# Both heads' score weights made together, FFN product between the q and k projections, output projection ahead of the norms

### What does this kernel compute?

```python
xn = layernorm(x)
q, k, v = heads(xn @ Wq.T), heads(xn @ Wk.T), heads(xn @ Wv.T)
q = q / max(norm(q, axis=-1))          # one maximum for each batch and head
k = k / max(norm(k, axis=-1))
kv = cumsum(k[..., :, None] * v[..., None, :], axis=2)
num = cumsum(v, axis=2) + einsum('bhnd,bhnde->bhne', q, kv)
den = arange(1, n + 1) + einsum('bhnd,bhnd->bhn', q, cumsum(k, axis=2))
s = (num / den[..., None]) as (b, n, h * d) @ Wo.T + bo
g = silu((silu(xn @ wg.T) * (xn @ wu.T)) @ wd.T)
out = x + s * g
```

### Which lines change?

In each step VectorE makes the weights of both heads one after the other, right behind the scores; ScalarE and GpSimd split both heads' weights there too. TensorE computes the FFN product between the projection of q and that of k, and the output projection directly before the norms; the spread of the norms follows the states directly. ScalarE takes the silu before the square of k. On VectorE `mix` moves ahead of the values and `ln_statistics` ahead of the norms. The prologue is ordered to match.

```diff
@@ GpSimd, step u @@
                     split_weights(u, 0)
+                    split_weights(u, 1)
                     if t == 0 and not last:
                         ln_rstd_of(b + 1)
                     if t == 0 and not first:
                         scale_gate(b - 1)
-                    split_weights(u, 1)
                     if u + 2 < PAIRS:
                         invert_norms(u + 2)
@@ TensorE, step u @@
                     if more:
-                        project_qk(n)
-                    if first and t == 0:
-                        scale_of_columns()
-                        pe.wait_ge(col_step, 1)
-                        sum_values(0, 1)
+                        project_q(n)

                     pe.wait_ge(weights_ready, 2 * u + 2)
...
                         ffn_up(b, t // 2 - 1)
                     if t == 7:
                         ffn_down(b)
+
+                    if more:
+                        project_k(n)
+                    if first and t == 0:
+                        scale_of_columns()
+                        pe.wait_ge(col_step, 1)
+                        sum_values(0, 1)
+                    if first and t == 2:
+                        pe.wait_ge(wo_hi_ready, 1)
+                        pe.wait_ge(wo_lo_ready, 1)
+                    if not (first and t < 2):
+                        project_out(u - 2)
...
                     states(u, half, pair, NP * b + (4 if t < 4 else 8))

-                    if first and t == 2:
-                        pe.wait_ge(wo_hi_ready, 1)
-                        pe.wait_ge(wo_lo_ready, 1)
-                    if not (first and t < 2):
-                        project_out(u - 2)
                     if more:
                         spread_norms(n)
@@ ScalarE, step u @@
                     if more:
                         square_q(n)
-                        square_k(n)
-                    copy_weights(u, 1)
-                    if first and t == 0:
-                        copy_sums(0, 1)
                     if t in (1, 3, 5):
                         silu_hidden(b, t // 2)
                     if t == 7:
...
                         act.activation(gate[:, :], b_f, ACT.Silu).then_inc(gate_ready, 1)
+                    if more:
+                        square_k(n)
+                    if first and t == 0:
+                        copy_sums(0, 1)
                     if more:
                         scale_q(n)
...
                         copy_weights(u + 1, 0)
+                        copy_weights(u + 1, 1)
@@ VectorE, step u @@
                         normalise(u - 1)
-                    make_weights(u, 1)
+                    if t == 2 and not first:
+                        mix(b - 1)
...
+                    if t in (5, 7) and b + 2 < NB:
+                        ln_statistics(b + 2, range(t - 5, t - 3))
...
-                    if t == 2 and not first:
-                        mix(b - 1)
...
                     if more:
                         norms_of_heads(n)
-                    if t in (5, 7) and b + 2 < NB:
-                        ln_statistics(b + 2, range(t - 5, t - 3))
                     if u + 1 < PAIRS:
                         make_weights(u + 1, 0)
+                        make_weights(u + 1, 1)
```

More of the change, by code:

```diff
@@ L608, in ffn_weights, with project_q @@
                 pe.wait_ge(ffn_lo_ready, count)
-            def project_qk(n):
+            def project_q(n):
                 t = n % NP
@@ L616, in project_qk, with project_k @@
                 split_product(q_bank(n), tile(wq_p, t), x_of(n // NP)).then_inc(q_ps, 1)
-                if n == 1:
-                    norms(0)
+            def project_k(n):
+                t = n % NP
                 if n in (0, 4):
@@ L787, in _ @@
             x_turned(0)
-            project_qk(0)
+            project_q(0)
+            project_k(0)
             spread_scale(1)
@@ L794, in _ @@
             pe.wait_ge(wv_scaled, 1)
-            project_qk(1)
+            project_q(1)
+            norms(0)
+            project_k(1)
             spread_norms(0)
@@ L1050, in _ @@
             copy_weights(0, 0)
+            copy_weights(0, 1)
             def body(b, first, last):
@@ L1382, in _ @@
             make_weights(0, 0)
+            make_weights(0, 1)
             def body(b, first, last):
```

### Where does the old version spend its time?

One profiled execution on the slowest core, in us unless ns is written; L12 is line 12 of the kernel. 1 busy time (PEld: TensorE's weight loads), 2 busy tenths in 40 slices (PEclk: granted clock), 3 DMA queues, 4 the chain that ended last, 5 costly groups with the idle time before them and its releaser, 6 DMA issues.

```text
span 1043.1 us, 38504 instructions
## 1 busy us (share of the span) xinstructions
PE 938.2 (90%) x15063; PEld 583.5 (56%) x15063; DVE 823.7 (79%) x1949; ACT 733.4 (70%) x1348; POOL 634.4 (61%) x668
## 2 busy tenths in 40 slices
PE   4789899998989999899999999999899999989985
PEld 1356565565655555565655655656555555656553
DVE  6878878878788888888778787788788878887772
ACT  5667777767767777676777777677677777777762
POOL 7456656565565565666565665665666665665663
PEclk8899999999999999999999999999999999999997
DMA  4143453533435253353534434344342544334441
GB/s 134 24 79 61 65 99 55 106 62 71 92 64 101 59 97 67 68 93 63 101 61 86 80 64 100 60 97 67 70 93 61 100 64 96 68 67 88 65 84 43
DMA packets 288820, 80.20 MB, mean 77 GB/s; under 512 B 262016, under 2 KB 288256, under 8 KB 288640
## 3 DMA queue, kind: packets, MB, share of 16 engines
q1 hardware_dynamic: 288640, 77.73, 39.7%
HBM read 11.08 MB, written 4.19 MB: 15 GB/s over the span
## 4 chain that ended last, share of the span: by engine, by line
issue 31%; POOL 26%; PE 14%; SPq 11%; DVE 11%; DMA 4%; ACT 3%; POOLq 0%; DVEq 0%
POOL w_lo L457 13%; POOL hid_lo L468 4%; DMA oT_lo<-o_lo 4%; POOL norm_inv L450 3%; POOL o_lo L463 3%; SPq L386 2%; SPq L369 2%; DVE q_lo L1200 2%; ACT k_hi L938 2%; SPq L383 2%; SPq L363 2%; PE b_s L584 2%; SPq L361 2%; POOL gate_up L483 1%; SPq L376 1%
## 5 line engine op out<-in xcount | busy, mean ns | idle before, releaser
L457 POOL TENSOR_TENSOR w_lo<-weights,w_hi 128x512 f16<-128x512 f32 x256 | 296.7, 1159 | 148.9 <-ACT w_hi L951 148.8
L938 ACT ACTIVATE k_hi<-b_k,norm_inv 128x512 f16<-128x512 f32 x127 | 87.2, 687 | 156.5 <-POOL norm_inv L450 156.5
L1165 DVE SCALAR_TENSOR_TENSOR weights<-b_s,causal 128x512 f32<-128x512 f32 x256 | 175.2, 685 | 26.5 <-PE b_s L667 24.7
L450 POOL TENSOR_TENSOR norm_inv<-norm_prod,minus_half 128x1 f32<-128x1 f32 x128 | 69.3, 541 | 203.9 <-DVE norm_prod L1194 200.9
L951 ACT ACTIVATE w_hi<-weights 128x512 f16<-128x512 f32 x256 | 159.6, 624 | 6.4 <-DVE weights L1165 4.6
L463 POOL TENSOR_TENSOR o_lo<-o,o_hi 128x512 f16<-128x512 f32 x127 | 146.9, 1157 | 2.1 <-ACT o_hi L964 2.1
L1205 DVE SCALAR_TENSOR_TENSOR k_lo<-b_k,norm_inv,k_hi 128x512 f16<-128x512 f32 x127 | 95.4, 751 | 66.7 <-ACT k_hi L938 66.7
L693 PE MATMUL b_o<-v_hi,w_hi 128*128 128x66 f16 x1024 | 114.7, 194 | 2.4 <-POOL w_lo L457 2.3
L693 PE MATMUL b_o<-v_lo,w_hi 128*128 128x66 f16 x1024 | 113.7, 193 | 0.0
L693 PE MATMUL b_o<-v_hi,w_lo 128*128 128x66 f16 x1024 | 113.0, 193 | 0.0
L944 ACT ACTIVATE v_hi<-b_s 128x512 f16<-128x512 f32 x128 | 76.3, 596 | 39.4 <-PE b_s L586 39.2
(11 more groups left out here) (255 smaller groups left out, 2938.3 us busy)
## 6 DMA issues: line engine op xcount, KB each, us to landing
x_in<-X SPq DMA_DIRECT2D x16, 256.0 KB
x_res<-X SPq DMA_DIRECT2D x16, 256.0 KB, 3.2
out<-out_sb SPq DMA_DIRECT2D x16, 256.0 KB, 2.7
k_tok<-k_hi SPq DMA_TRANSPOSE x128, 2.3
k_tok<-k_lo SPq DMA_TRANSPOSE x128, 2.4
oT_hi<-o_hi SPq DMA_TRANSPOSE x127, 3.1
oT_lo<-o_lo SPq DMA_TRANSPOSE x127, 2.4
wv<-WvT SPq DMA_DIRECT2D x1, 512.0 KB, 3.8
```

The costliest lines, as they stand in the source:

```text
L450: pool.tensor_tensor(norm_inv[:, :], norm_prod[:, :], minus_half[:, 0:1], ALU.pow)\
L457: pool.tensor_tensor(w_lo[:, h], weights[:, h], w_hi[:, h], ALU.subtract).then_inc(w_lo_ready[h], 1)
L938: act.activation(k_hi[:, n % 2], k_bank(n), ACT.Copy, scale=norm_inv[:, 0:1]).then_inc(k_hi_ready, 1)
L1165: dve.scalar_tensor_tensor(out=weights[:, h], in0=b_s_both[:, h].rearrange("p (c q) -> p c q", c=C), scalar=W_SCALE, in1=causal_all, op0=A ...
```

### How fast was the old version?

| | before |
|---|---|
| median of 3 executions | 1044.87 us (1043.01 to 1045.35) |
| the profiled execution's own time | 1044.85 us |
| its span in the profile | 1043.1 us |
| TensorE matmul (PE) busy | 938.2 us, 90% |
| TensorE weight load (PEld) busy | 583.5 us, 56% |
| VectorE (DVE) busy | 823.7 us, 79% |
| ScalarE (ACT) busy | 733.4 us, 70% |
| GpSimd (POOL) busy | 634.4 us, 61% |
| DMA, share of 16 engines, queue q1 | 39.7% |

### Faster or slower?

Change in run time: +8.5%.

The changed kernel took 1133.12 us (1130.91 to 1134.65), against 1043.94 us of the kernel before (four executions, 1041.46 to 1045.35): a ratio of 1.0855, 95% interval 1.0826 to 1.0885. It is 89 us slower. The profiled execution took 1130.91 us, its span is 1129.2 us; the granted TensorE clock is the same (0.987, 0.986 before).

What follows compares the result with a forecast made beforehand. The prediction took TensorE to bound the kernel, busy for 938.2 us of the 1043.1 us span. Its terms, -26 - 10 + 18 = -18 us, were rounded to -15, giving 1030 us, range 1006 to 1056.

Steps and rivals of the forecast that it cites:

- The step that failed: Output projection on TensorE: starting 1.22 us earlier is paid whole where transposes come late, once in each of 15 batches, +18 us.
- the FFN product's wait: TensorE's 26.5 us wait for the second head's weights should go almost whole with both heads' weights back to back: -26 us.
- the norms' wait: TensorE's 21.1 us wait for the square of k, covered by the output projection ahead; half counted as recovered: -10 us.
- The spread: TensorE's spread, now behind the states alone: its 6.9 us wait need not grow much; sum rounded from -18 to -15.
- The way to slower that I named: Loop from k's scaling through squares, norms and inverse becomes the limit: +38 us over 126 pairs, about 1065 us; slower 0.28.

### Why was the prediction wrong?

The forecast was 1030 us, 15 faster; the kernel took 1133.12 us, 89 slower.

- **Main cause.** Placing the output projection ahead of the norms put the norms into a loop with the period of one step, and made that loop longer than the step: the projection waits for the transposed outputs (2.43 us from issue to landing), the transposition for GpSimd's low parts of the outputs (1.16 us), those follow in GpSimd's order the inverse of the norms (0.54 us) and in four of eight steps another low part (1.28 us for the hidden rows), and the inverse needs the norms, which TensorE now computes only after that projection. One turn is 7.72 or 8.92 us, and the steps went from 7.72 to 8.41 us in the mean. TensorE's wait for the transposed outputs went from 17.9 us in 15 steps to 127.1 us in 113. The move alone, made in the kernel before, gave 1138.98 us (95 us slower); the move alone undone in the changed kernel gave 1068.29 us; and with the move kept, but the outputs' high and low parts made ahead of the states' high parts on ScalarE and of the inverse on GpSimd, the kernel took 1045.70 us, no slower than before.

- **The step that failed** was "where the transposes come late, as they do once a batch, this is paid whole: 15 x 1.22 = +18 us", the price of starting the output projection 1.22 us earlier. The wait that this term stands for grew by 109 us. I took the 15 recorded waits for the only steps that could be hurt. A step without a wait has a margin, and I didn't read it. In the kernel before, the queue's timeline has these two transpositions:

```profile
516.09 1.19 SPq L376 DMA_TRANSPOSE oT_lo<-o_lo  x1
...
522.56 1.19 SPq L376 DMA_TRANSPOSE oT_lo<-o_lo  x1
```

  and TensorE's timeline the projection that needs the first of them:

```profile
519.25 0.39 PE L584 MATMUL b_y<-oT_hi,wo_hi 128*128 128x512 f16 x1
```

  With 2.43 us to landing the first was there at 518.52, 0.73 us ahead of its projection; the second at 524.99, 1.34 us ahead of the one at 526.33. Moving the projection 1.22 us forward uses up the first margin and leaves 0.12 us of the second. Worse, the move doesn't only use a margin: it puts the norms behind the projection, so that a late projection makes the next low parts late as well, and a delay isn't made up in the next step. In the old order the loop existed too, but only the spread and what follows it stood behind the projection. In the changed kernel's chain the stretch from the start of the norms through VectorE's low part of q to its next operation is 1.8 us (552.02 to 553.86); without it the turns would be about 5.9 and 7.1 us, an estimate from those rows, both below the mean step of 7.72 us in the kernel before.

- **Right: the FFN product's wait** for the second head's weights, forecast to go almost whole, went from 26.5 to 0.3 us. With both heads' weights kept together and TensorE's step as before, the kernel took 1016.32 us, 28 us faster than before: this part of the change is a gain. (VectorE's two smaller moves were kept with it; no run divides them from it.)

- **Right in sign, with a cost that I missed: the norms' wait.** It went from 21.1 to 3.4 us, where half was forecast. The output projection ahead of the norms does cover it, as I wrote. But the change made the wait that it has to cover larger. With the FFN product between q and k, nothing stands between k's projection and the norms while ScalarE squares k (0.60 us); the output projection is what fills that time in the changed kernel. With the projection alone put back, the norms waited 102.6 us in all. The 0.73 us that TensorE then waits in a step are a cost of the FFN product's new place that the sum didn't have; putting the FFN product and the silu back as well took the kernel from 1068.29 to 1016.32 us. So the measured +89 us are, in the order of these runs, about -28 for the weights together, +52 for the places of FFN product and silu, +65 for the output projection. The shares depend on that order: made first, in the kernel before, the projection's move alone costs 95 us.

- **The spread.** That its wait need not grow held: 6.9 us became 2.5. The 3 us that the sum was rounded by for it were not needed there; but its matmuls took longer, 264 ns in the mean instead of 218, about 12 us of busy time that the sum left at nothing.

- **The way to slower that I named** (ScalarE's copies and silu making the loop through the squares the limit) isn't what happened: in the changed kernel the norms wait 3.4 us for the squares, and with the second head's copy still ahead of the squares the kernel with TensorE's step as before was 28 us faster. The silu was counted in three of eight pairs; the diff moves it in four, since the gate's silu is ahead of the square of k too. In the kernel with the projection alone put back the square of k started 0.03 to 0.04 us after k's last matmul, with a silu ahead of it or without.

### What carries over to other kernels?

Before moving a consumer forward, read the margin of the steps in which it does not wait (landing of its operand to its start), not only its total wait; here the two steps read had 0.73 and 1.34 us, which a wait of 17.9 us in 15 other steps does not tell. Then follow the operand's producers back in each engine's own order: if one of them needs something that will now stand behind the consumer, the move closes a loop, and its period, summed from the rows, is the new step wherever it is longer than the old one. Such a loop can be cut on the engines that make the operand: making it earlier there, on GpSimd and on ScalarE (56% and 63% busy), gave back 87 us without touching TensorE. Cut at only one of the two, it closed another way, in 7.73 us, and the kernel still took 1102.39 us.

### What did the runs show of the hardware?

An operation of VectorE on a single column of SBUF (product of two columns, scaled by a third) took 0.22 us in the mean in the changed kernel. With GpSimd's low parts of the outputs moved ahead of the inverse of the norms, that 128x512 subtraction began 0.10 us before the product in the step read; the product took 1.07 us and ended with it, and over the whole kernel its mean was 0.99 us. With the subtraction made earlier still, ahead of the product in most steps, the mean was 0.26 us. The Trainium skill, "SBUF — State Buffer", section "SBUF: two separate sides", says that VectorE and GpSimd share a pair of ports as an exclusive lock: between a VectorE operation with two SBUF inputs and a GpSimd operation that reads SBUF, the one that starts first has the pair for its whole length, and the other blocks. This trace agrees: the product ended at 563.38 us and the subtraction at 563.37 us.

The queue's issue of the same transposition of the outputs' high parts is 1.19 us at the least; the longest was 2.51 us in the kernel before and 3.17 us in the one with both heads' weights together and TensorE's step as before. The runs don't show what sets this; in the kernel with GpSimd's order alone changed, the loop held such an issue of 2.08 us.
